# Cross-attention and an int8 linear: two half-batches in a hardware loop become sixteen unrolled units of 512 or 384 rows

## The edit

A batch becomes two units, of four tiles (512 rows) and three tiles (384 rows), each with its own maxima, accumulators (two banks of `pc` each) and row sums. The units run one after the other, 12 chunks each, and all 192 chunks are written out with no hardware loop; a chunk's product comes three chunks after its scores, with six probability buffers of 512 columns instead of four of 896. g of batches 1 and 2 is made before the first chunk, that of 3 and 4, 5 and 6, and 7 between the chunks (112 columns for a head, 56 for batch 7). Before the first chunk only the 12 maxima chunks of unit 0 are left. All of M is made between the first chunks. The context load of batch 0 is issued ahead of the rest of x. VectorE takes three low parts of a batch (8 of 24 before, 18 in the last batch), GpSimd the others. The first output projection of a pair has nine heads (eight before), and that of the last pair comes in the last unit.

```diff
-LAG = 2
-NPB = 4
+TILES = [range(0, 4), range(4, NR)]
+NU = 2 * B
+LAG = 3
+NPB = 6
+OUT_HEADS = [range(0, 9), range(9, H)]
+LO_DVE = [(5, 8), (6,)]
...
+def side_uses():
+    for c in (0, 1):
+        yield -1, 0, "ct", (0, c)
+    for m in range(len(TILES[0]) * NC):
+        yield -1, 1, "max", (0, m)
+    yield -1, 2, "mrow", (0,)
+    for u in range(NU):
+        b, part, n0 = u // 2, u % 2, NT * u
+        if u > 0:
+            yield n0 + 5, 0, "ut", (u - 1,)
+        if u + 1 < NU:
+            yield n0 + 11, 0, "mrow", (u + 1,)
+        if part == 0:
+            for j, m in zip(range(1, 10), range(9)):
+                yield n0 + j, 1, "max", (u + 1, m)
+            if b + 1 < B:
+                for j, c in zip((0, 2, 4), range(NC)):
+                    yield n0 + j, 2, "ct", (b + 1, c)
+            if b % 2 == 0 and b >= 2:
+                for j, q in zip((1, 3, 6, 8), range(4 if b + 1 < B - 1 else 2)):
+                    yield n0 + j, 2, "g", (b + 1, q)
+            if b % 2 == 0 and b >= 2:
+                yield n0 + 7, 0, "out", (b // 2 - 1, 1)
+            if u == 2:
+                for j, m in zip((5, 8), range(2)):
+                    yield n0 + j, 2, "rhs", (m,)
+        else:
+            if u + 1 < NU:
+                for j, m in zip(range(10), (0, 1, 2, 4, 5, 6, 8, 9, 10, 11)):
+                    yield n0 + j, 1, "max", (u + 1, m)
+                for j, m in zip((2, 5), (3, 7)):
+                    yield n0 + j, 2, "max", (u + 1, m)
+            if b % 2 == 1:
+                yield n0 + 8, 0, "out", (b // 2, 0)
...
-            for head in range(H):
-                g_rest_out(head)
...
+            def product_of_g(bank, b, q):
+                two = 0 < b < B - 1
+                heads = range(4 * q, 4 * q + 4) if two else range(HG * q, HG * q + HG)
+                cols, wide = slice(b * Q, (b + 1 + two) * Q), (1 + two) * Q
+                for i, head in enumerate(heads):
+                    part = bank[0:DC, i * wide:(i + 1) * wide]
                     pe.matmul(part, G_hi[:, head, :], xnT_hi[:, cols], start=True, stop=False)
                     pe.matmul(part, G_hi[:, head, :], xnT_lo[:, cols], start=False, stop=False)
                     mm = pe.matmul(part, G_lo[:, head, :], xnT_hi[:, cols], start=False, stop=True)
...
-            run_steps(pe, step)
+            for n in range(NT * NU):
+                side_work(n, 0)
+                second_pass(n)
+                side_work(n, 1)
+                if n >= LAG:
+                    p_times_c(n - LAG)
+                if n in M_AT:
...
+                    product_of_m(pc[:, 2 + m % 2], m)
+                side_work(n, 2)
...
+                for i, r in enumerate(TILES[uu % 2]):
+                    rows = slice(i * 128, (i + 1) * 128)
+                    acc = pc[:, 2 * (uu % 2) + i // 2, (i % 2) * CN:(i % 2 + 1) * CN]
```

More of the change, by code:

```diff
@@ L63 @@
 WARM_UP = 10
-TAIL_WARM = {("ut", 0): 10, ("ut", 1): 5, ("ft", 0): 16}
+TAIL_WARM = {"ut": 12, "ft": 16}
 NFFN = 10
[L68 to L79, removed]
@@ L90 @@
[L90 to L108, removed]
@@ L111 @@
[L111 to L156, removed]
@@ L159 @@
[L159 to L184, removed]
@@ new lines, with unit_rows, width @@
+LO_DVE = [(5, 8), (6,)]
+def unit_rows(u):
+    tiles = TILES[u % 2]
+    return slice((u // 2) * ROWS + tiles[0] * 128, (u // 2) * ROWS + (tiles[-1] + 1) * 128)
+def width(u):
+    return len(TILES[u % 2]) * 128
+def side_uses():
[32 more added lines that the diff above has]
+                yield n0 + 8, 0, "out", (b // 2, 0)
+            if b % 2 == 0 and b >= 2:
+                yield n0 + 1, 2, "ft", (b // 2 - 1,)
+                yield n0 + 3, 2, "fm", (b // 2 - 1,)
+    last = NT * NU
+    yield last, 0, "ut", (NU - 1,)
+    yield last, 0, "out", (NP - 1, 1)
+    yield last, 0, "ft", (NP - 1,)
+    yield last, 0, "fm", (NP - 1,)
@@ new lines, with count_up_to, low_of, lows_up_to @@
+SIDE = [use for _, use in sorted(enumerate(side_uses()), key=lambda x: (x[1][0], x[1][1], x[0]))]
+PLACE_OF = {(what, args): k for k, (n, place, what, args) in enumerate(SIDE)}
+AT = {}
+for _k, (_n, _place, _what, _args) in enumerate(SIDE):
+    AT.setdefault((_n, _place), []).append((_k, _what, _args))
+def count_up_to(k, what):
+    return sum(w == what for _, _, w, _ in SIDE[:k + 1])
+def low_of(n):
+    return n % NT in LO_DVE[n // NT % 2]
+def lows_up_to(n):
+    by_dve = sum(low_of(i) for i in range(n + 1))
+    return by_dve, n + 1 - by_dve
@@ L337, in build @@
[L337 to L354, removed]
+        const_step, const_ready = sem("const_step"), sem("const_ready")
@@ L491, in project_out, with first_pass @@
-            def project_out(s, k, m):
-                bank = side_bank(s, k)
-                ku = use_of(s.schedule, "ut", m)
-                pe.wait_ge(side_free[ku % 2], s.freed(ku + 2))
-                for h in range(HG):
-                    head = m * HG + h
+            def first_pass(k, uu, m):
+                b = uu // 2
+                r, c = TILES[uu % 2][m // NC], m % NC
+                if m == 0 and uu % 2 == 0 and b > 0:
+                    kc = PLACE_OF["ct", (b, NC - 1)]
+                    pe.wait_ge(ct_hi_done, count_up_to(kc, "ct"))
+                    if b in (1, 2):
+                        pe.wait_ge(g_pro_copied, 6)
+                    else:
+                        kg = PLACE_OF["g", (b - 1 + b % 2, 3 if b < B - 1 else 1)]
+                        pe.wait_ge(g_hi_done, count_up_to(kg, "g"))
+                if uu == 0 and m == 0:
+                    pe.wait_ge(ct_hi_done, 2)
+                    pe.wait_ge(g_pro_hi, 1)
+                if uu == 0 and m == NC - 1:
+                    pe.wait_ge(ct_pro_hi, 1)
+                if uu == 0 and m == 3 * NC:
+                    pe.wait_ge(g_pro_hi, 2)
+                pe.matmul(side_bank(k)[:, 0:CW], g_hi[:, b * ROWS + r * 128:b * ROWS + (r + 1) * 128],
+                          cT_hi[0:DC, b % 2, c * CW:(c + 1) * CW], start=True, stop=True).then_inc(max_full, 1)
@@ new lines, in turn_max, with turn_u @@
+            def turn_max(k, uu):
+                bank = side_bank(k)
+                pe.wait_ge(neg_max_done, uu + 1)
+                for i, r in enumerate(TILES[uu % 2]):
+                    mm = pe.matmul(bank[DC:DC + 1, i * 128:(i + 1) * 128], neg_max[:, r:r + 1], ident16[:, :],
+                                   start=True, stop=True)
+                mm.then_inc(mrow_full, 1)
+            def turn_u(k, uu):
+                bank = side_bank(k)
+                pe.wait_ge(u_done, uu + 1)
+                for i, r in enumerate(TILES[uu % 2]):
+                    mm = pe.transpose(bank[0:DC, i * 128:(i + 1) * 128], u[:, r, :], ident[:, :])
+                mm.then_inc(ut_full, 1)
@@ L498, in project_out @@
+            def project_out(k, p, m):
+                bank = side_bank(k)
+                wait_freed(pe, PLACE_OF["ut", (4 * p + 2 + m,)])
+                if (p, m) == (0, 0):
+                    pe.wait_ge(M_lo_done, 4)
+                for head in OUT_HEADS[m]:
                     hi = uT_hi[:, head].rearrange("c b q -> c (b q)")
                     lo = uT_lo[:, head].rearrange("c b q -> c (b q)")
-                    pe.matmul(bank[0:PAIR, 0:D], hi, M_hi[:, head, :], start=(h == 0), stop=False)
+                    first, last = head == OUT_HEADS[m][0], head == OUT_HEADS[m][-1]
+                    pe.matmul(bank[0:PAIR, 0:D], hi, M_hi[:, head, :], start=first, stop=False)
@@ L501, in project_out, with turn_q @@
                     pe.matmul(bank[0:PAIR, 0:D], hi, M_lo[:, head, :], start=False, stop=False)
-                    mm = pe.matmul(bank[0:PAIR, 0:D], lo, M_hi[:, head, :], start=False, stop=(h == HG - 1))
+                    mm = pe.matmul(bank[0:PAIR, 0:D], lo, M_hi[:, head, :], start=False, stop=last)
                 mm.then_inc(out_full, 1)
-            def turn_q(s, k, m):
-                bank = side_bank(s, k)
-                pe.wait_ge(ffn_step, s.pairs(NFFN, NFFN))
+            def turn_q(k, p):
+                bank = side_bank(k)
+                pe.wait_ge(ffn_step, NFFN * (p + 1))
@@ new lines, in side_work, with second_pass @@
+            def side_work(n, place):
+                for k, what, args in AT.get((n, place), []):
+                    WORK[what](k, *args)
+            def second_pass(n):
+                uu, j = n // NT, n % NT
+                b2 = uu // 2 % 2
+                kv, cols = slice(j * KP, (j + 1) * KP), unit_rows(uu)
+                if j == 0:
+                    wait_freed(pe, PLACE_OF["mrow", (uu,)])
+                    b = uu // 2
+                    if uu == 0:
+                        pe.wait_ge(ct_pro_lo, 1)
+                        pe.wait_ge(g_pro_lo, 2)
+                        pe.wait_ge(cT_ones, 2)
+                    elif uu % 2 == 0:
+                        for c in range(NC):
+                            wait_freed(pe, PLACE_OF["ct", (b, c)])
+                        if b in (1, 2):
```

(280 more changed lines are left out.)

750 lines of the change are left out of this document (271 added, 479 removed).

## The computation

```python
def reference(x, ctx_768, w_q, w_k, w_v, w_out, b_out, rhs):      # x [8,56,128], ctx_768 [8,1500,96]
    # _L0_xattn_ref, 16 heads of 64, on layernorm(x):
    q = (xn @ w_q).reshape(B, SQ, 16, 64); k = (ctx @ w_k)...; v = (ctx @ w_v)...
    attn = softmax(einsum('bqhd,bkhd->bhqk', q, k) * 64 ** -0.5, axis=-1)
    x = x + einsum('bhqk,bkhd->bqhd', attn, v).reshape(B, SQ, 1024) @ w_out + b_out
    # _L0_ffn_ref on layernorm(x): rows and columns quantised to int8, product in int32
    return x + (q_lhs @ q_rhs) * lhs_scale * rhs_scale
```

## Baseline

| | value |
|---|---|
| time, median of 3 (lowest to highest) | 324.44 us (324.25 to 329.99) |
| profiled execution: its own time | 324.1 us |
| its span in the trace | 322.3 us |
| busy: TensorE / VectorE / ScalarE / GpSimd | 303.4 / 242.3 / 159.8 / 164.8 us |
| mean granted TensorE clock | 0.995 |
| chain that ended last: TensorE, VectorE, issue, ScalarE | 72%, 13%, 6%, 6% |

### Its profile

One profiled execution on the slowest core, in us unless ns is written; L12 is line 12 of the kernel. 1 busy time (PEld: TensorE's weight loads), 2 busy tenths in 40 slices (PEclk: granted clock), 3 DMA queues, 4 the chain that ended last, 5 costly groups with the idle time before them and its releaser, 6 DMA issues.

```text
span 322.3 us, 8050 instructions
## 1 busy us (share of the span) xinstructions
PE 303.4 (94%) x2818; PEld 235.5 (73%) x2818; DVE 242.3 (75%) x457; ACT 159.8 (50%) x319; POOL 164.8 (51%) x172
## 2 busy tenths in 40 slices
PE   7699996999999999999899989999999989999995
PEld 6655784777776877787667777686778776778894
DVE  5788787867887686877986878868984868885464
ACT  2499762456544652456445643466345633456510
POOL 4155574755844593457645764449435925452200
PEclk9999997999999999999999999999999999999999
DMA  5520101000010001000100010000000000000000
GB/s 170 165 81 3 62 12 71 2 0 2 15 59 3 1 8 68 0 9 0 69 3 0 0 53 19 0 7 0 0 0 0 0 0 0 0 8 3 2 2 7
DMA packets 3732, 7.30 MB, mean 23 GB/s; under 512 B 232, under 2 KB 2392, under 8 KB 3712
## 3 DMA queue, kind: packets, MB, share of 16 engines
q1 hardware_dynamic: 3456, 6.11, 5.6%
q10 hardware_dynamic: 256, 0.92, 0.9%
HBM read 6.80 MB, written 0.23 MB: 22 GB/s over the span
## 4 chain that ended last, share of the span: by engine, by line
PE 72%; DVE 13%; issue 6%; ACT 6%; DMA 2%; POOL 0%; POOLq 0%; SPq 0%; DVEq 0%
PE pc L581 15%; PE scores L556 11%; PE scores L557 10%; PE scores L558 9%; PE side L471 9%; PE pc L583 8%; DVE prob_lo L1017 4%; DVE maxes L857 4%; PE side L422 3%; DMA x_in<-in_x 2%; PE side L479 1%; ACT g_hi L721 1%; ACT g L723 1%; ACT uT_hi L743 1%; PE side L488 1%
## 5 line engine op out<-in xcount | busy, mean ns | idle before, releaser
L1126 POOL TENSOR_TENSOR prob_lo<-prob 125x448 f16<-125x448 f32 x118 | 112.6, 962 | 122.1 <-ACT prob L764 122.0
L764 ACT ACTIVATE prob<-scores 125x448 f32<-125x448 f32 x192 | 103.0, 545 | 91.8 <-PE scores L558 89.0
L857 DVE TENSOR_REDUCE maxes<-side 128x1 f32<-128x500 f32 x168 | 110.9, 673 | 13.9 <-PE side L471 9.4
L581 PE MATMUL pc<-cn,prob 125*128 125x193 f16 x672 | 96.4, 248 | 0.0
L583 PE MATMUL pc<-cn,prob_lo 125*128 125x97 f16 x672 | 92.6, 207 | 0.0
L581 PEld LDWEIGHTS pc<-cn,prob 125*128 125x128 bf16 x672 | 65.7, 98 | 8.0 <-issue 1.8
L583 PEld LDWEIGHTS pc<-cn,prob_lo 125*128 125x128 f16 x672 | 65.9, 98 | 7.4
L556 PE MATMUL scores<-g_lo,cT_hi 97*125 (+1 forms) x192 | 69.5, 362 | 0.1
L471 PE MATMUL side<-cT_hi,g_hi 96*128 96x500 f16 x168 | 63.2, 376 | 5.4 <-DVE maxes L857 5.1
L557 PE MATMUL scores<-g_hi,cT_lo 96*125 (+1 forms) x192 | 68.0, 354 | 0.0
L558 PE MATMUL scores<-g_hi,cT_hi 96*125 (+1 forms) x192 | 67.3, 351 | 0.0
(11 more groups left out here) (129 smaller groups left out, 321.4 us busy)
## 6 DMA issues: line engine op xcount, KB each, us to landing
c<-in_ctx SPq DMA_DIRECT2D x8, 562.5 KB
wq<-in_L_xattn_w_q ACTq DMA_DIRECT2D x1, 512.0 KB, 4.4
wo<-in_L_xattn_w_out SPq DMA_DIRECT2D x1, 512.0 KB, 5.1
wk<-in_L_xattn_w_k ACTq DMA_DIRECT2D x1, 384.0 KB, 5.7
wv<-in_L_xattn_w_v SPq DMA_DIRECT2D x1, 384.0 KB, 3.7
out_y<-y SPq DMA_DIRECT2D x4, 56.0 KB, 1.6
x_in<-in_x SPq DMA_DIRECT2D x1, 168.0 KB, 5.9
rhs_in<-in_L_ffn_rhs SPq DMA_DIRECT2D x1, 64.0 KB, 8.9
```

Source lines behind the costliest of these rows:

```text
L581: pe.matmul(acc, prob_hi[:, j % NPB, rows], cn[:, b2, j, 0:CN], start=(j == 0 and r < 4), stop=False, skip_group_check=True)
L764: act.activation(prob[:, j % NPB, half * HALF:(half + 1) * HALF], scores[0:KP, half, 0:HALF], ACT.Exp).then_inc(exp_done, 1)
L857: dve.tensor_reduce(maxes[:, m // NC, m % NC:m % NC + 1], side[:, k % 2, 0:CW], AX.X, ALU.max).then_inc(side_free[k % 2], 1)
L1126: pool.tensor_tensor(prob_lo[:, j % NPB, cols], prob[:, j % NPB, cols], prob_hi[:, j % NPB, cols], ALU.subtract).then_inc(lo_pool, 1)
```

## Timing with the edit

The edit cost 10.4% of the run time.

The changed kernel took 360.39 us (median of four, 355.95 to 361.65) against 325.48 us; the fast runs alone, without the slowest run of either kernel, give a ratio of 1.104, with a 95% interval of 1.090 to 1.119. The profiled execution took 360.13 us, with a span of 358.3 us (322.3 before).

The account below looks back on a forecast made before the run. TensorE was taken to bound the kernel between 90 and 300 us. Gains of 8, 2.5, 3 and 3 us against plus 7.5 summed to minus 9: from 324.4 to about 315 us, range 306 to 322.

Parts of the forecast that it names:

- In the loop about 0.9 us of each 35 is idle: In the loop, 6 us idle in all; spread side work and a three-chunk lag may win half: minus 3 us.
- the prediction's 5.7: Among the chunks, g of five batches moved into the loop: 13,440 columns on TensorE, 5.7 us.
- Columns, plus 7.5 us: TensorE work moved into the loop: g 5.7, maxima products 1.9, half of M 0.9, batch 1's g minus 1.1.
- the half of M that moved: In the loop, half of M moved among the chunks adds 0.9 us of TensorE time.
- Before the first chunk, minus 8 us: Before the first chunk, fewer g copies and 12 maxima instead of 21 start scores at 26.5 us, not 34.5.
- Batch 0, minus 2.5 us: In batch 0, TensorE's 2.5 idle of 11 us go with later small-linear work and spread maxima.
- The end, minus 3 us: After the last scores, 11.3 us shrink by 3: three tiles to turn, seven heads to project, not seven and sixteen.
- The rival in the prediction: Among the chunks, GpSimd's low parts delay products 1 us in each of 16 units: 332 us; chance of slower 0.10.

## Review

### Why the prediction was wrong

The forecast was 315 us and the kernel took 360. Its bound was right: TensorE sets the pace among the chunks, and score and product columns stay what they were. The step that failed is "In the loop about 0.9 us of each 35 is idle [...]; spread side work and a lag of three chunks may win half: minus 3". TensorE's waits among the chunks, counted from the starts of its matmuls, grew instead, from 24.6 to 46.7 us, and that is the main cause of the slower time: 22.1 of 36.0 us of span. Side work stands in TensorE's own queue between the matmuls of the chunks, and an operation whose input isn't ready stops the chunks too. The change kept distances of two or three chunks while a chunk became half as long.

- **u, the result that TensorE turns for the output projection.** The kernel before took u two 896-row chunks ahead of its first turning; after, two chunks of 384 or 512 rows. In a unit of 384 rows that is about 2.2 us, in which VectorE divides, GpSimd adds behind its low parts, and TensorE then waits 1.5 us, for u and for the bank of its turning. Turned two chunks later in the units of 384 rows alone, the kernel took 351.8 us and 8.0 us of waits were gone from these units.
- **The small linear.** Its quantising chain now lies in the last chunks of the units that make g, ahead of the row of maxima that the next unit's scores need. VectorE's low part there took 2.50 us while GpSimd did low parts of its own, and TensorE waited for it 1.4 us at a product and then 1.7 us for the row. With the chain put into the next unit, the low part took 0.96 us, two of the three units were 3.2 us shorter and the third 1.3, and the kernel took 351.6 us.
- **g between the chunks.** Its products were counted as columns only. Without g of batches 3 to 7 the kernel took 346.0 us: 5.8 us of columns, as the prediction's 5.7 had it, and 6.6 us of waits in the three units that make g. In the first of these, 1.8 of 2.7 us had stood behind VectorE's low part and row, so this cost and the one before overlap.
- With all three changed the kernel took 335.0 us; 16.6 us of the waits were gone. That run does without 5.8 us of columns that the kernel needs, so it is no kernel to compare with the 325 us of before. The other 5.5 us of additional waits were not taken apart; the unit in which the small linear's weights are now quantised waits 2.7 us more than a like one without.

**Columns, plus 7.5 us:** they grew by 8.1 us to the end of the kernel, nearly as forecast. Up to the last scores they grew by 11.7, since 3.6 us of work that stood behind these now stands ahead of them. One term was half its size: the half of M that moved is sixteen matmuls, 1.7 us, where 0.9 us was the price of eight.

**Before the first chunk, minus 8 us:** the first scores came 1.6 us earlier. ScalarE's copies left the chain and TensorE's columns there fell by 8.6 us, from 23.1 to 14.4, much as forecast. But TensorE waited for w_k until 8.9 us and later for VectorE's maxima (1.4 us more of waits than before), and ran long stretches at half clock, to which the count gives 5.6 us; a pair of 96-column fp32 products of G added 0.21 us instead of 0.11. In the profiled executions of the changed kernel and of four variants with this same opening, the first scores came from 31.5 us, with 4.3 us put down to half clock, to 34.5, with 7.8. Putting the load order back changed nothing (360.7 us). Why the clock fell there and not before is open: TensorE waited in the opening of both kernels, 10.5 us before and 11.9 after.

**Batch 0, minus 2.5 us:** its waits fell by 1.5 us, from 5.5 to 3.9, and the next batch's first unit took them back with the small linear's weights.

**The end, minus 3 us:** 2.2 us, right in size, but in part by work moved ahead of the last scores.

**The rival in the prediction** had GpSimd hold back the products by 1 us in each of 16 units. Its price of 332 us leaves the stalls as won; with no stall won, its own terms give about 337. The side was right and the place wrong: the matmuls of the product had 3.5 us of idle time before them in the whole kernel. GpSimd did harm through u and through VectorE instead, and most of those 3.5 us are the product that waited for VectorE's low part of 2.50 us, twice, though the profile puts them down to ScalarE.

**The clock.** One timed execution of the changed kernel had a mean granted clock of 1.00 and took 355.95 us; three at 0.953 to 0.957 took 360.1 to 361.7. By that, half clock would account for 4 to 6 us of the loss, and 30 us remain without it. Its price isn't settled. The count by starts gives it its most: the first unit lasted 23.3 us with 3.0 put down to half clock, and 21.6 in three variants that ran it at full clock. And without g between the chunks, two executions at 0.99 took 346.2 and 346.4 us, two at 0.96 and 0.97 took 345.8 and 343.0.

### What to carry to other kernels

When work is cut into finer units, every hand-over across engines whose distance was counted in units gets shorter in time: write each one down as its chain of durations beside the time between its two places, before counting any gain. On an engine that works in order, price side work by the state of its input and of its bank as well as by its columns. A last chunk's chain that the next unit's first matmul needs should have nothing else ahead of it on its engine.

### What the hardware showed that was not expected

How long a VectorE subtraction with both inputs in SBUF takes depends on what GpSimd is doing. In the kernel before, 58 of 74 low parts of 448 columns took 0.61 to 0.63 us; the other 16, each with GpSimd at work for more than half of its length, took 1.11 to 1.95 us. In the changed kernel, with 168 low parts on GpSimd instead of 118, the 24 left on VectorE took 0.56 to 2.50 us, and each of them began while a GpSimd operation ran. All sixteen of 512 columns ended 0.54 to 0.55 us after the GpSimd operation that held them, and seven of the eight of 384 columns 0.41 us after it; with GpSimd idle at their start, low parts of 384 columns took 0.54 to 0.55 us in other runs. So VectorE waited out the running operation and then did its own. The two that took 2.49 and 2.50 us waited out two: GpSimd's next subtraction had begun 0.04 us before its first one ended. The small linear's subtract-and-scale, one SBUF input and two columns of scalars, took 1.06 us beside GpSimd and 0.36 us at the end with GpSimd idle. After more low parts were handed to GpSimd, those that stayed on VectorE were slower: 24 cost 30.4 us, where 74 cost 59.1.

The Trainium skill, "SBUF — State Buffer", section "Who interferes with whom", says that a VectorE instruction with two SBUF inputs contends with a GpSimd instruction that reads SBUF. The trace agrees: the low part of 2.50 us began 0.09 us behind the first of three GpSimd subtractions of 3.48 us together, and took 0.96 us where it began in the last 0.42 us of one.
